# Query blocks of the attention stage copied by SyncE into a ring with static addresses, bucket ends filled from DRAM

### What does this kernel compute?

```python
qkv = x @ Wqkv + bqkv                      # x: layer-normed, 3125 x 256
q, k, v = ...                              # 16 heads; 8, 8 and 16 wide
s, t = edge_index                          # 50000 edges, sorted by s
qe = q[s] * SCALE + (edge_attr @ Wq_rpe + bq_rpe)
ke = k[t] + (edge_attr @ Wk_rpe + bk_rpe)
compat = einsum('ehd,ehd->eh', qe, ke)
attn = segment_softmax(compat, s)
out = segment_sum(v[t] * attn, s)
x = x + out
x = x + ffn(layernorm(x))                  # half of the rows, picked by top_k
```

### Which lines change?

Three edits. First, the q blocks: TensorE used to read four bucket numbers into registers for each batch and to address `q_sb` by them. Now SyncE reads them and copies, for each pair of tiles, the block (128 partitions of 768 bytes) by DMA within SBUF into `q_pair`, a ring of four batches, and TensorE reads that at fixed addresses and waits for the copies. Second, of the loads that ended `place_edges`, only the first record block stays there; the second and third block and the row of part ends are issued by SyncE inside `attend`, after the copies for the first chunk. Third, the empty records for the last pair of each bucket are copied from the last pair of the record array in DRAM, in 16 rows of 3840 bytes, and not from SBUF in 128 rows of 480 bytes. Three small weight buffers now live only in `place_edges`, which makes room.

```diff
--- before.py
+++ after.py
@@ -84,9 +84,6 @@
         }
         c["rec"] = lasting("rec", [128, RING, SC, WIDE])
         c["end_row"] = lasting("end_row", [1, NT // PT, 2])
-        c["wrpe"] = lasting("wrpe", [AK, 2, QK])
-        c["wrest"] = lasting("wrest", [AK, 2, 2, QK])
-        c["wparts"] = lasting("wparts", [AK, 3, 2, QK], BF16)
         c["wstack"] = lasting("wstack", [KS, 2, QK], BF16)
         c["records_in"] = [keep.enter_context(nc.semaphore(f"records_in{i}")) for i in range(RING)]
         c["ends_in"] = keep.enter_context(nc.semaphore("ends_in"))
@@ -194,14 +191,14 @@
                 sp.dma_start(attr_sb[EP - 1:EP, 0:TAIL * ATTRS], attr_tail).then_inc(edges_in, 16)
                 sp.wait_ge(prefilled, 16 * 4)
                 sp.wait_ge(pair_step, 2)
-                pairs_v = records.rearrange("(t p r) w -> t p (r w)", p=128, r=2)
+                pairs_v = records.rearrange("(t p r) w -> t p (r w)", p=16, r=PAIR // 16)
                 for first_bucket in range(0, NB, 5):
                     _, pairs = nc.values_load_multi_w_load_instructions(
                         last_pair_i[0:1, first_bucket:first_bucket + 5], engines=[SP_ENGINE], min_val=0, max_val=NT // 2 - 1,
                         skip_runtime_bounds_check_because="ends of buckets, at least 1 pair and at most NT / 2, less 1, clamped at 0")
                     for pair in pairs:
                         sp.dma_start(pairs_v[bass.ds(pair, 1)].rearrange("a p f -> p (a f)"),
-                                     empty[:, 0:2].rearrange("p r w -> p (r w)")).then_inc(prefilled, 16)
+                                     pairs_v[NT // 2 - 1]).then_inc(prefilled, 16)
 
             @block.scalar
             def _(act):
@@ -351,6 +348,9 @@
         spread = sb("spread", [BN, 3])
         normed = sb("normed", [BN, DIM])
         normed_t = sb("normed_t", [128, 2, BN])
+        wparts = sb("wparts", [AK, 3, 2, QK], BF16)
+        wrest = sb("wrest", [AK, 2, 2, QK])
+        wrpe = sb("wrpe", [AK, 2, QK])
         kv_out = sb("kv_out", [BN, KV])
         bq_scaled = sb("bq_scaled", [BN, QK])
 
@@ -417,11 +417,7 @@
             for u in range(2):
                 sp.wait_ge(scattered[u], 16 * HALF * ((GROUPS + 1 - u) // 2))
             records_v = records.rearrange("(n t p) w -> n p t w", t=SC, p=128)
-            for u in range(RING):
-                sp.dma_start(c["rec"][:, u], records_v[u]).then_inc(c["records_in"][u], 16)
-            part_v = records.rearrange("(a j s) w -> a j s w", a=1, s=PT * 128)
-            with nc.allow_non_contiguous_dma(reason="two words of each part, once"):
-                sp.dma_start(c["end_row"][:], part_v[:, :, 0:PT * 128:PT * 128 - 1, SRC]).then_inc(c["ends_in"], 16)
+            sp.dma_start(c["rec"][:, 0], records_v[0]).then_inc(c["records_in"][0], 16)
 
         @block.gpsimd
         def _(pool):
@@ -473,7 +469,7 @@
                     act.wait_ge(node_transposed, node + 1)
                     act.activation(normed_t[:].rearrange("p a b -> p (a b)"), X0[:, 0:2 * BN], ACT.Copy).then_inc(normed_rows, 1)
 
-            wrpe, wparts, wstack = c["wrpe"], c["wparts"], c["wstack"]
+            wstack = c["wstack"]
             act.dma_start(wrpe[0:ATTRS, 0, :], Wq).then_inc(c["weights_in"], 16)
             act.dma_start(wrpe[ATTRS:AK, 0, :], bq.rearrange("(a n) -> a n", a=1)).then_inc(c["weights_in"], 16)
             act.dma_start(wrpe[0:ATTRS, 1, :], Wk).then_inc(c["weights_in"], 16)
@@ -578,7 +574,6 @@
             nc.vector.tensor_scalar(bq_scaled[:], bqkv_sb[:, 0:QK], -SCALE, None, ALU.mult).then_inc(bias_ready, 1)
             dve.wait_ge(bias_ready, 1)
             steps(dve, step)
-            wrpe, wrest, wparts = c["wrpe"], c["wrest"], c["wparts"]
             wpart_step = c["wpart_step"]
             dve.wait_ge(c["weights_in"], 64)
             nc.vector.tensor_scalar(wrpe[:, 0], wrpe[:, 0], -1.0, None, ALU.mult).then_inc(wpart_step, 1)
@@ -707,6 +702,7 @@
         rescale = sb("rescale", [BN, HEADS])
         weights = sb("weights", [128, SC, HEADS])
         weighted = sb("weighted", [128, 2, BATCH, HEADS, VD])
+        q_pair = sb("q_pair", [BN, NBATCH, 2, 3, QK], BF16)
 
         P_rows, P_q, P_k, P_max = ps("ps_rows"), ps("ps_q"), ps("ps_k"), ps("ps_max")
         P_parts = P_rows[0:KS, 0:BATCH * 64].bitcast(BF16)
@@ -718,6 +714,7 @@
         cleared = sem("cleared")
         records_free = sem("records_free2")
         indices_seen = sem("indices_seen")
+        q_in = [sem(f"q_in{b}") for b in range(NBATCH)]
         kv_in = [sem(f"kv_in{i}") for i in range(RING * NBATCH)]
         distance_ready = sem("distance_ready")
         onehot_ready = sem("onehot_ready")
@@ -803,6 +800,15 @@
         @block.sync
         def _(sp):
             records_v = records.rearrange("(n t p) w -> n p t w", t=SC, p=128)
+            def query_blocks(n):
+
+                for b in range(NBATCH):
+                    B = n * NBATCH + b
+                    if not isinstance(n, int) or n > 0:
+                        sp.wait_ge(q_ready, B - 1)
+                    for k, g in enumerate(buckets(SP_ENGINE, B * BATCH, BATCH)[::2]):
+                        sp.dma_start(q_pair[:, b, k], c["q"][:, bass.ds(g, 1)].rearrange("p a j d -> p (a j) d")).then_inc(q_in[b], 16)
+
             def chunk(n, r, u):
 
                 sp.wait_ge(score_ready, n * NBATCH + 1)
@@ -810,7 +816,16 @@
                 sp.wait_ge(src_wide_ready, n + 1)
                 sp.sem_inc(records_free, 1)
                 sp.dma_start(rec[:, u], records_v[bass.ds(n, 1)].rearrange("a p t w -> p (a t) w")).then_inc(records_in[u], 16)
-
+                query_blocks(n)
+
+            query_blocks(0)
+            sp.dma_start(rec[:, 1], records_v[1]).then_inc(records_in[1], 16)
+            part_v = records.rearrange("(a j s) w -> a j s w", a=1, s=W)
+            with nc.allow_non_contiguous_dma(reason="two words of each part, once"):
+                sp.dma_start(end_row[:], part_v[:, :, 0:W:W - 1, SRC]).then_inc(ends_in, 16)
+            sp.dma_start(rec[:, 2], records_v[2]).then_inc(records_in[2], 16)
+            for n in range(1, RING):
+                query_blocks(n)
             all_chunks(sp, chunk, 1)
 
         @block.gpsimd
@@ -1158,12 +1173,12 @@
                     pe.wait_ge(ends_in, 16)
                     nc.tensor.matmul(P_max[0:HEADS, 0:2 * NPART], ones[0:1, 0:HEADS], end_row[:].rearrange("a j e -> a (j e)"), start=True, stop=True).then_inc(ends_spread, 1)
                 if exists(B):
-                    regs = buckets(PE_ENGINE, B * BATCH, BATCH)
+                    pe.wait_ge(q_in[bb], g * 32 + 32)
                     pe.wait_ge(node_rows_ready, B + 3)
                     pe.wait_ge(product_ready, B + 1)
                     for k in range(BATCH):
                         cols = slice(k * 128, (k + 1) * 128)
-                        q = c["q"][:, bass.ds(regs[k], 1)].rearrange("p a j d -> p (a j) d")
+                        q = q_pair[:, bb, k // 2]
                         nc.tensor.matmul(P_q[:, cols], attr_rows[:, bb % 2, cols], wstack[:, 0, :], start=True, stop=False)
                         for j in range(3):
                             last = nc.tensor.matmul(P_q[:, cols], node_rows[:, bb % 2, cols], q[:, j], start=False, stop=j == 2)
```

### What did one profiled run look like?

One profiled execution on the slowest core, in us unless ns is written; L12 is line 12 of the kernel. 1 busy time (PEld: TensorE's weight loads), 2 busy tenths in 40 slices (PEclk: granted clock), 3 DMA queues, 4 the chain that ended last, 5 costly groups with the idle time before them and its releaser, 6 DMA issues. The chain is left out here.

```text
span 1486.1 us, 32202 instructions
## 1 busy us (share of the span) xinstructions
PE 1243.7 (84%) x8383; PEld 957.2 (64%) x8384; DVE 1061.2 (71%) x2962; ACT 681.7 (46%) x1738; POOL 873.5 (59%) x858
## 2 busy tenths in 40 slices
PE   6377787877788776389999999999999988489997
PEld 5365666666567655266776777677777765367776
DVE  9465665666556655258788778778788877788993
ACT  0032222222222222377777777777787763233332
POOL 0067777777777777577777777777777761000000
PEclk9975555555555565589999999999999998699999
DMA  9301110111011101555655665665665673401002
GB/s 209 96 25 34 35 35 28 34 35 34 28 34 34 35 28 35 137 162 159 169 157 163 171 164 158 172 170 152 171 171 152 170 123 40 150 5 41 0 0 87
DMA packets 120858, 141.04 MB, mean 95 GB/s; under 512 B 77350, under 2 KB 97910, under 8 KB 120566
## 3 DMA queue, kind: packets, MB, share of 16 engines
q0 software_dynamic: 41216, 100.18, 24.7%
q1 hardware_dynamic: 75870, 36.36, 9.9%
q10 hardware_dynamic: 3736, 4.06, 1.0%
HBM read 117.05 MB, written 23.43 MB: 95 GB/s over the span
## 5 line engine op out<-in xcount | busy, mean ns | idle before, releaser
L827 POOL DMA_INDIRECT kv<-kv_rows,rec x448 | 476.1, 1063 | 158.0 <-issue 137.0
L436 POOL DMA_INDIRECT edge_records<-record,slot x392 | 394.2, 1006 | 136.2 <-issue 128.6
L1091 PE MATMUL ps_z<-weighted,onehot 128*128 128x272 f32 x896 | 240.5, 407 | 0.5 <-DVE weighted L1057 0.5
L1091 PEld LDWEIGHTS ps_z<-weighted,onehot 128*128 128x128 f32 x896 | 161.5, 193 | 32.5 <-issue 4.0
L629 PEld LDWEIGHTS ps_a<-running,low_rows 128*128 128x128 f32 x784 | 148.0, 286 | 33.6 <-issue 33.6
L629 PE MATMUL ps_a<-running,low_rows 128*128 128x25 f32 x784 | 145.9, 345 | 9.5 <-issue 9.4
L854 ACT ACTIVATE distance<-iota_row,rec 128x128 f32<-128x128 f32 x448 | 142.1, 396 | 0.0
L1057 DVE TENSOR_TENSOR weighted<-kv,weights 128x1024 f32<-128x1024 f32 x112 | 136.3, 1217 | 3.9 <-ACT weights L895 3.9
L619 PE MATMUL ps_a<-ident_bf,low_b 128*128 128x128 bf16 x392 | 93.7, 286 | 48.8 <-DVE same_before L541 48.8
L1169 PE MATMUL ps_q<-q_sb,node_rows 128*128 x1344 | 134.2, 223 | 0.0
L1134 PE MATMUL ps_k<-kv,ident 128*128 128x512 f32 x224 | 126.5, 648 | 0.0
(11 more groups left out here) (224 smaller groups left out, 2315.9 us busy)
## 6 DMA issues: line engine op xcount, KB each, us to landing
rec<-edge_records SPq DMA_DIRECT2D x28, 480.0 KB, 5.5
kv<-kv_rows,rec POOLq DMA_INDIRECT x448, 3.2
edge_records<-record,slot POOLq DMA_INDIRECT x392, 2.2
kv_rows<-kv_out SPq DMA_DIRECT2D x25, 192.0 KB
x_sb<-in_x_dram ACTq DMA_DIRECT2D x1, 3072.0 KB
attr_sb<-in_edge_attr_dram SPq DMA_DIRECT2D x1, 2646.0 KB
x_again<-in_x_dram SPq DMA_DIRECT2D x4, 640.0 KB, 4.5
out_dram<-x_again SPq DMA_DIRECT2D x4, 640.0 KB
```

Source lines behind the costliest of these rows:

```text
L436: nc.gpsimd.indirect_dma_start(out=records, out_offset=bass.IndirectOffsetOnAxis(ap=slot[:, u, k:k + 1], axis=0), in_=record[:, u, k, :], ...
L827: nc.gpsimd.indirect_dma_start(out=kv[:, u, t, :], out_offset=None, in_=kv_rows, in_offset=bass.IndirectOffsetOnAxis(ap=rec[:, u, t, DST:D ...
L1091: last = nc.tensor.matmul(P_z[2 * (bz % 2) + k][0:BN, 0:ACCW], onehot[:, pz, bz * BATCH + 2 * k + t], weighted[:, bz % 2, 2 * k + t].rearr ...
```

### What were the times without the change?

| what | value |
|---|---|
| time, median of 3 | 1491.67 us (1490.93 to 1491.97) |
| the profiled execution | 1488.14 us, its span 1486.1 us |
| TensorE matmul busy | 1243.7 us, 84% |
| VectorE busy | 1061.2 us, 71% |
| GpSimd busy | 873.5 us, 59% |
| ScalarE busy | 681.7 us, 46% |
| mean granted clock of TensorE | 0.823 |
| DMA | 141.04 MB in 120858 packets |

### What happened to the run time?

The kernel now needs 1.3% more time.

The changed kernel takes 1511.71 us against 1491.3 us, a ratio of 1.0133 (95% interval 1.0117 to 1.0149): slower by about 20 us. The profiled executions have spans of 1506.3 and 1486.1 us.

| stretch | before, us | after, us | difference |
|---|---|---|---|
| start to the first meeting of the engines (first GpSimd memset of the placing stage) | 67.13 | 72.03 | +4.9 |
| from there to the first record load | 534.25 | 535.29 | +1.0 |
| first record load to GpSimd's first gather | 8.08 | 5.11 | -3.0 |
| first gather to the first load of the feed-forward stage | 659.0 | 676.0 | +17.0 |
| the rest | 217.65 | 217.8 | +0.2 |

A forecast was written before the change was run, and what follows sets the result against it. TensorE, busy 96.6 of 100 us, was taken to set the attention stage's pace. Gains of 3 us (loads), 1 us (register reads) and 0.5 us (bucket ends) off 1491.7 us gave 1487.2 us, range 1481 to 1496.

The forecast's parts named there:

- TensorE sets the pace: Attention stage: TensorE busy 96.6 of 100 us; dropping its four register reads per batch gives back 0 to 4 us, 1 counted.
- The zero in the idle column: Attention stage: in 550 us no TensorE idle time stands before the query matmuls that used the register address.
- The strongest way to the other side: Attention stage: copies stretch GpSimd's slackless gathers 2%, 28 times 0.45 us more, kernel about 1499 us; slower overall given 0.20.
- The order of the loads: Start of attention stage: one record load first; engines meet about 4.9 us earlier, first gather and what follows 3 us earlier.
- The bucket ends: Filling bucket ends, 25 SyncE transfers in 17.21 us: new source and fewer packets leave issues and reads, gain 0 to 1 us.
- The sum: Whole kernel: 3 + 1 + 0.5 = 4.5 us off 1491.7, so 1487.2 us.

### Why was the prediction wrong?

**Main cause.** The kernel is 20 us slower because GpSimd's gathers wait more often and longer for VectorE. In the attention stage GpSimd issues one gather after another, 448 in all, 16 for each of 28 chunks, and a gather that begins while VectorE multiplies two SBUF operands is held, and ends about 0.82 us after the multiply does. With query blocks at fixed addresses TensorE's second batch of a chunk takes 2.80 us where it took 3.12 us; the multiply that follows comes 4.73 us after the last and not 4.88 us; a gather that used to begin 0.03 us ahead of it now begins 0.11 us behind its start and takes 1.92 us, not 0.95 us. Gathers of more than 1.7 us number 28 and not 4. The stretch, which is the time above 0.95 us of all gathers together, rises from 51.1 to 71.8 us, and a chunk lasts 22.85 us and not 22.07 us. The stage, from the first gather to the first load of the feed-forward stage, rises from 659.0 to 676.0 us. With the multiply pushed back by a needless sum of 0.28 us per chunk, and nothing else altered, the stretch fell to 39.1 us, the chunk to 21.60 us, and the kernel took 1477.75 us, 0.9928 (0.991 to 0.9946) of the kernel before.

The stretch does not turn into stage time one for one. From the first gather to the last the profiles show 10.3 us more (621.8 and 632.1 us): 20.7 us of stretch, less 10.4 us that GpSimd used to spend between gathers, most of it in one wait of 8.0 us for a record block. The other 6.8 us lie after the last gather (37.2 and 43.9 us to the end of the stage), and what makes them is not settled.

The Trainium skill, "SBUF — State Buffer", in the section "SBUF: two separate sides", has VectorE and GpSimd take one pair of ports by an exclusive lock, and a VectorE operation with two SBUF inputs takes it against a GpSimd operation that reads SBUF. The traces agree in that direction: gathers begun under the multiply, whose inputs `kv` and `weights` both lie in SBUF, are held to 0.82 us past its end; the gather takes its row numbers from `rec`, which lies in SBUF. The same section warns that VectorE, while it runs an operation in a 2-port performance mode, can keep GpSimd from writing the descriptors of its DMAs; whether the multiply holds a gather in this way no run here shows. In the other direction the section lets whoever starts first block the other fully; the multiply at 908.53, begun 0.03 us into a gather of 0.95 us, still took 1.22 us, and there the measurement decides.

**TensorE sets the pace, and taking its register reads away gives back 0 to 4 us, 1 us counted.** This is the step that failed, in sign and in size. TensorE did become faster, and by more than the bound: in chunks in which it did not wait for gathered rows it took 21.6 us where it took 22.07 us, 0.47 us less, which over 28 chunks would be 13 us (an estimate from these two numbers). But that was taken for a gain because the stage was read as TensorE's alone. GpSimd had next to no idle time either, 0.30 us between two gathers and 9.6 us of waits in the whole stage, and the effect went through it with the other sign: 17.0 us lost. The zero in the idle column before the query matmuls did not show the hold-up, because it lies inside them: two groups of three took 0.45 and 0.51 us where the same group at fixed addresses takes 0.33 us. Nor was it the reads: with the reads kept and fixed addresses the kernel took 1510.45 us.

**The strongest way to the other side: the gathers have no slack, and if the copies stretch them by 2% the kernel takes about 1499 us.** Half right, and it stood as a rival only. The gathers were the weak point and were stretched, from 1.073 to 1.124 us or by 5%. The cause named was wrong: with no copies after the first chunk the kernel took 1506.29 us, and with all copies made but TensorE addressing the old blocks by register 1492.97 us. The step also took a mean of 1.073 us for a property of the gather, when it is 0.95 us with a minority of longer ones whose length says where they began. And it put 0.33 us between gathers, 22.4 us for 16 of them against TensorE's 21.8 us; the usual gap is 0.30 us, since the mean of 0.33 holds one wait of 8.0 us for a record block, and in the trace both engines took about 22.1 us per chunk.

**The order of the loads: the meeting of the engines after placing comes 4.9 us earlier and the first gather 3 us.** Right in size for the gather, 1 us too much for the meeting. Counted from the first record load it came at 5.11 us and not 8.08 us, 3.0 us earlier, and the meeting at 3.37 us and not 7.27 us, 3.9 us earlier. With this part of the change alone the kernel took 1484.9 us, a ratio of 0.998 (0.9971 to 0.999), 3.5 us less.

**The bucket ends: another source and fewer packets leave issues and reads in place, 0 to 1 us gained.** Wrong in sign. The issue of one transfer from DRAM to DRAM takes 0.517 us where the one from SBUF took 0.332 us; 25 of them 21.89 us for 17.21 us, and all engines stood until 72.03 us and not 67.13 us. Alone it cost the kernel 2 us (1.0016, 1.0007 to 1.0026), the attention stage of that profile being 2.3 us shorter; why it was is open.

**The sum.** The prediction had -3 us for the loads, -1 us for TensorE and -0.5 us for the bucket ends, and came to 1487 us. Between the profiles it is -3.0 us to the first gather, +4.9 us for the fill, +17.0 us for the attention stage, and 1.2 us more in the stages around it. Not settled is what the copies cost by themselves: with them and the old addressing the stage was 662.5 us, with the new load order and no copies 659.3 us, a difference of 3 us with one profile of each.

### What carries over to other kernels?

When two engines are both without idle time in a loop, neither is "the" limit; ask of a change on one of them where its work will fall in time against the other's. If an operation has a mean above its usual duration, list the longer ones beside what the neighbouring engine runs at their start before pricing anything by the mean. To test such a case, shift one operation by a tenth of a microsecond with work that is known not to collide, and see whether adding work makes the kernel faster.

### What did the runs show of the hardware?

- A gather by indirect DMA on GpSimd takes 0.95 us, and up to 1.98 us if it begins just after VectorE began a multiply of two SBUF tensors; it ends 0.81 to 0.84 us after the multiply. The other way round nothing is held: in the kernel before, 100 gathers began up to 0.95 us ahead of such a multiply, none took over 1.0 us, and no multiply took over 1.26 us.
- Of VectorE's other work, the scans of 0.75 us that read two SBUF tensors held gathers (24 begun under one took 1.09 to 1.33 us in the kernel before). A sum of 128x128 into 128x1 did not (25 gathers, 0.94 or 0.95 us), nor did the product of `keys` with `ps_q`, whose second operand lies in PSUM (33 gathers in the kernel before, 0.94 or 0.95 us).
- A memset of 128x112 with the multiply right behind it held gathers begun under it (24, of 1.98 to 2.03 us), while gathers begun under a memset of 128x6800 with nothing behind it took 0.95 us; what the short one does by itself is open.
- With an operand addressed by register, 77 of 296 groups of three matmuls took over 0.36 us, up to 0.55 us, and a chunk took TensorE 22.07 us; with fixed addresses 0.33 us was usual, none of 289 took over 0.36 us, and a chunk without a wait for gathered rows took 21.6 us. Four register reads per batch cost nothing that shows.
- SyncE took 0.517 us to issue a transfer of 60 KB from DRAM to DRAM in 16 rows, and 0.332 us for the same bytes from SBUF in 128 rows.
